# A graph and expert layer on one core: expert groups of 3, 4, 4, 4, 4, 3, 3 tiles instead of 4, 4, 4, 4, 3, 3, 3

## The diff under test

The first group has three tiles, and tile 3 goes to the second. Its aggregation moves behind the projections of the first group and behind its first layer; the aggregation of tile 4 moves into the group. Two function tables of ScalarE are loaded earlier, the low part of expert 0's weights is cut later, and the buffers of the residual rows are counted from tile 3. The first group stands outside the loops of all engines, the loops run over groups 1 to 3.

```diff
-SIZES = (4, 4, 4, 4, 3, 3, 3)
+SIZES = (3, 4, 4, 4, 4, 3, 3)
+FIRST = SIZES[0]
...
-EVAC_TURNS = {13: 0, 20: 1, 26: 2}
+EVAC_TURNS = {13: 0, 20: 1, 27: 2}
...
 # ScalarE
             load_weights(2)
+            load_table(ACT.Gelu, 0)
             agg_high(0, 2)
...
             load_weights(3)
-            agg_low(TG - 1)
-            agg_high(0, 3)
-            for t in range(TG):
+            load_table(ACT.Sqrt, 1)
+            for t in range(FIRST):
                 deviation(0, t)
                 norm(0, t)
...
-            agg_low(TG)
             softmax(0)
+            agg_low(FIRST)
             weights_high(2)
...
-            with act.Fori(1, 3) as g:
+            with act.Fori(1, 4) as g:
                 group(g, True, True)
-            for g in range(3, NG):
+            for g in range(4, NG):
...
 # VectorE
             agg_cut(0, 2)
+            weights_low(0)
             add_agg(2)
             mlp(0)
-            agg_sum(TG - 1, ags[:, TG - 1, :])
-            agg_own(0, 3, ags[:, 3, :])
             residual(0, 0)
-            agg_cut(0, 3)
             residual(0, 1)
             scales(0, 0)
             residual(0, 2)
             scales(0, 1)
-            add_agg(3)
-            one_hot(TG, 0)
-            residual(0, 3)
+            x2_cut(0, 0)
             scales(0, 2)
-            x2_cut(0, 0)
-            scales(0, 3)
-            for t in range(1, TG):
+            for t in range(1, FIRST):
                 x2_cut(0, t)
...
 # TensorE
             agg_transpose(0, 0)
-            agg(TG - 1, 0)
...
             mlp(0)
             project_agg(2)
-            agg(TG - 1, 1)
-            for t in range(3):
+            agg(FIRST, 0)
+            for t in range(FIRST):
                 project_mlp(t)
-            agg_transpose(0, 3)
-            project_agg(3)
-            project_mlp(3)
-            agg(TG, 0)
-            for t in range(TG):
+            for t in range(FIRST):
                 x2_transpose(0, t)
             layer1(0, 0)
             route(0)
-            agg(TG, 1)
+            agg(FIRST, 1)
...
-            with pe.Fori(0, 3) as g:
+            group(0, True, True)
+            with pe.Fori(1, 4) as g:
                 group(g, True, True)
```

More of the change, by code:

```diff
@@ L210, in lo_of, with slot_of @@
             return wlo0[:, :, :, :] if e == 0 else wlo[:, e - 1, :, :, :]
+        def slot_of(q, t):
+            return (sum(SIZES[1:q]) + t) % 2 if isinstance(q, int) and q else t % 2
         def base_of(q, t, i):
@@ L215, in base_of @@
                 return bs0[:, t - 2, i, :]
-            return bs[:, (first(q) + t) % 2 if isinstance(q, int) else t % 2, i, :]
+            return bs[:, slot_of(q, t), i, :]
         B = [ctx.enter_context(nc.psum_tensor(f"bank{i}", [128, 512], f32)) for i in range(8)]
@@ L298, in first @@
         def first(q):
-            return sum(SIZES[:q]) if isinstance(q, int) else q * TG
+            return sum(SIZES[:q]) if isinstance(q, int) else q * TG - (TG - FIRST)
         def cols(q):
@@ L414, in _ @@
                     sp.wait_ge(S["fb_over"], 1)
-                if BASE_TURN <= t < BASE_TURN + TG:
+                if BASE_TURN <= t < BASE_TURN + FIRST:
                     load_first(t - BASE_TURN)
@@ L423, in next_base @@
             def next_base(tile):
-                sp.wait_ge(S["bs_used"], tile - (3 if tile < TG + 2 else 1))
-                load_base(tile, tile % 2)
-            for tile in (TG, TG + 1):
+                sp.wait_ge(S["bs_used"], tile - (FIRST - 1 if tile < FIRST + 2 else 1))
+                load_base(tile, (tile - FIRST) % 2)
+            for tile in (FIRST, FIRST + 1):
                 next_base(tile)
-            sp.wait_ge(S["mp_ps"], TG)
+            sp.wait_ge(S["mp_ps"], FIRST)
             for k in range(XT):
@@ L675, in agg_high @@
                     .then_inc(S["mt_hi"], 1)
-            for t in range(NT + 2):
+            for t in range(NT + 3):
                 if EARLY <= t < NT:
                     kv_high(t)
-                if t >= 2:
+                if 2 <= t < NT + 2:
                     kv_deviation(t - 2)
@@ L759, in load_weights, with load_table @@
                 act.dma_start(wraw[:, e - 1, :, :, :], wffn_d[:, e, :, :, :]).then_inc(S[f"w_in{e}"], 16)
+            def load_table(function, at):
+                act.activation(lg2[:, 0, at:at + 1], epsc[:P, :], function)
             load_weights(1)
             load_weights(2)
+            load_table(ACT.Gelu, 0)
             agg_high(0, 2)
+            n = cols(0)
             for c in range(2):
                 act.wait_ge(S["g_ps"], c + 1)
-                act.activation(t2[:, c, :], H2P[c][:, 0:GN], ACT.Gelu, bias=cm[:, c:c + 1]).then_inc(S["g_act"], 1)
+                act.activation(t2[:, c, 0:n], H2P[c][:, 0:n], ACT.Gelu, bias=cm[:, c:c + 1]).then_inc(S["g_act"], 1)
             act.wait_ge(S["g_act"], 2)
-            act.activation(gT[:, 0, :, :], t2[:, :, :], ACT.Copy).then_inc(S["g_hi"], 1)
+            act.activation(gT[:, 0, :, 0:n], t2[:, :, 0:n], ACT.Copy).then_inc(S["g_hi"], 1)
             load_weights(3)
-            agg_low(TG - 1)
-            agg_high(0, 3)
-            for t in range(TG):
+            load_table(ACT.Sqrt, 1)
+            for t in range(FIRST):
                 deviation(0, t)
@@ L778, in _ @@
                     load_weights(t + 3)
-            x2_high(0, 3)
+            x2_high(0, FIRST - 1)
+            load_weights(6)
             load_weights(7)
@@ L1062, in agg_own @@
                 else:
-                    dve.wait_ge(S[f"bs_in{(first(q) + t) % 2 if isinstance(q, int) else t % 2}"], 32 * ((first(q) + t) // 2) if isinstance(q, int) else q * 64 + t // 2 * 32)
+                    tiles_in = (sum(SIZES[1:q]) + t) // 2 + 2 if isinstance(q, int) else (q - 1) * 2 + (t // 2 + 2)
+                    dve.wait_ge(S[f"bs_in{slot_of(q, t)}"], tiles_in * 32)
                 dve.wait_ge(S["agg_evac"], first(q) + (t + 2))
@@ L1178, in _ @@
             agg_own(0, 1, ags[:, 1, :])
-            one_hot(TG - 1, 1)
+            one_hot(FIRST, 1)
             dve.wait_ge(S["bn_sd"], 1)
@@ L1199, in _ @@
             agg_own(0, 2, ags[:, 2, :])
-            weights_low(0)
             dve.wait_ge(S["wm_ps"], 1)
@@ L1344, in _ @@
                 dve.wait_ge(S[f"win_in{k}"], (NT + 3 - k) // 4 * 16)
-            one_hot(TG, 1)
             weights_low(1)
             cut_low("l1", 0, 0)
+            softmax(0)
             agg_add(1, 0)
-            one_hot(TG + 1, 0)
-            softmax(0)
+            one_hot(FIRST + 1, 0)
             router_weights(0)
+            link(dve.tensor_scalar(wT[:, :], ident[0:96, :], 0.0, None, ALU.mult))
             weights_low(2)
@@ L1415, in _ @@
             group(0, True, True)
-            with dve.Fori(1, 3) as g:
+            with dve.Fori(1, 4) as g:
                 group(g, True, True)
-            for g in range(3, NG):
+            for g in range(4, NG):
                 group(g, g < NG - 1, g < NG - 2)
@@ L1680, in x2_transpose @@
                 if alone(q):
-                    pe.wait_ge(S["mt_lo"], mt_count(q, X_AT[t]) - 1)
+                    pe.wait_ge(S["mt_lo"], mt_count(q, x_at(q, t)) - 1)
                 else:
```

## The program it belongs to

```python
xn = layernorm(x)
x = x + gcn(xn) + mix(xn)        # gcn: gather rows by src, segment-sum by dst; mix: linear attention, then an MLP with gelu
f = layernorm(x)
w = softmax(f @ Wr + br)         # 8 experts, all of them used for every node
h = relu(bn1(einsum('bfd,edh->bfeh', f, W1) + b1))
h = relu(bn2(einsum('bfeh,ehk->bfek', h, W2) + b2))
y = einsum('bfeh,ehd->bfed', h, Wo) + bo
x = x + einsum('bfed,fe->bfd', y, w)
```

## Baseline

| | |
|---|---|
| median of 3 runs | 797.78 us (796.5 to 801.84) |
| profiled execution | 795.22 us, span 793.5 us |
| PE busy | 715.3 us (90%) |
| POOL (GpSimd) busy | 498.0 us (63%) |
| DVE busy | 504.8 us (64%) |
| ACT busy | 430.1 us (54%) |
| gathers, L501 | 450, 1049 ns each |
| chain that ended last | POOL 41%, PE 33%, issue 15% |

### One profiled run, no edit

One profiled execution on the slowest core, in us unless ns is written; L12 is line 12 of the kernel. 1 busy time (PEld: TensorE's weight loads), 2 busy tenths in 40 slices (PEclk: granted clock), 3 DMA queues, 4 the chain that ended last, 5 costly groups with the idle time before them and its releaser, 6 DMA issues.

```text
span 793.5 us, 12655 instructions
## 1 busy us (share of the span) xinstructions
PE 715.3 (90%) x4190; PEld 604.7 (76%) x4190; DVE 504.8 (64%) x1059; ACT 430.1 (54%) x710; POOL 498.0 (63%) x493
## 2 busy tenths in 40 slices
PE   1677999677898979999899999999999999989896
PEld 1555777464676858888788888888899999989896
DVE  7988977674568546656566566665656556645544
ACT  2975433244565535654556545665555656656663
POOL 7116777777778877777777777777277767710000
PEclk9956999898899999999999999999999999999999
DMA  9738667578333353343543334433334444300000
GB/s 316 281 97 263 187 194 228 186 245 311 93 102 105 96 166 115 106 116 106 166 129 108 108 105 158 126 107 114 89 98 121 126 140 120 111 24 1 21 2 17
DMA packets 52481, 105.19 MB, mean 133 GB/s; under 512 B 13217, under 2 KB 29363, under 8 KB 52240
## 3 DMA queue, kind: packets, MB, share of 16 engines
q0 software_dynamic: 22608, 62.29, 26.9%
q1 hardware_dynamic: 28816, 36.79, 13.9%
q10 hardware_dynamic: 1008, 5.51, 1.8%
HBM read 88.21 MB, written 19.62 MB: 136 GB/s over the span
## 4 chain that ended last, share of the span: by engine, by line
POOL 41%; PE 33%; issue 15%; DVE 5%; DMA 4%; ACT 1%; POOLq 0%; ACTq 0%; SPq 0%; DVEq 0%
POOL G L501 40%; PE bank L1495 5%; PE bank L1658 3%; PE bank L1660 3%; PE bank L1659 3%; PE bank L1639 3%; PE bank L1640 3%; PE bank L1625 3%; PE bank L1645 3%; PE bank L1627 3%; PE bank L1626 3%; DMA G<-table_d,win 2%; DVE oneB L880 1%; DVE oneA L880 1%; POOL table_d L516 1%
## 5 line engine op out<-in xcount | busy, mean ns | idle before, releaser
L501 POOL DMA_INDIRECT G<-table_d,win x450 | 472.0, 1049 | 157.5 <-issue 134.7
L714 ACT ACTIVATE t<-bank,bnbi,bnsc 128x512 f32<-128x512 f32 (+2 forms) x224 | 155.9, 723 | 143.7 <-PE bank L1645 72.6
L1221 DVE TENSOR_TENSOR h<-t,h 128x1024 fp32r<-128x1024 f32 (+2 forms) x112 | 121.5, 1093 | 160.6 <-ACT h L724 160.4
L724 ACT ACTIVATE h<-t 128x1024 fp32r<-128x1024 f32 (+2 forms) x112 | 105.6, 950 | 56.4 <-PE bank L1660 56.0
L1495 PE MATMUL bank<-G,oh 128*128 128x512 f16 x450 | 114.2, 402 | 19.1 <-DMA G<-table_d,win 19.1
L1658 PE MATMUL bank<-whi,h 128*128 128x256 f32 (+1 forms) x400 | 114.2, 285 | 3.5 <-DVE acc L1318 3.5
L1659 PE MATMUL bank<-wlo,h 128*128 128x256 f32 (+1 forms) x400 | 112.9, 282 | 0.0
L1660 PE MATMUL bank<-whi,h 128*128 128x256 f32 (+1 forms) x400 | 112.8, 282 | 0.0
L1495 PEld LDWEIGHTS bank<-G,oh 128*128 128x128 f16 x450 | 59.8, 141 | 56.5 <-issue 22.6
L1625 PE MATMUL bank<-x2T,whi 128*128 128x512 f32 (+2 forms) x224 | 88.1, 393 | 0.9 <-DVE x2T L1238 0.9
L1627 PE MATMUL bank<-x2T,wlo 128*128 128x512 f32 (+2 forms) x224 | 82.7, 369 | 0.0
(11 more groups left out here) (240 smaller groups left out, 1186.9 us busy)
## 6 DMA issues: line engine op xcount, KB each, us to landing
G<-table_d,win POOLq DMA_INDIRECT x450, 2.8
xnT_d<-xT SPq DMA_DIRECT2D x25, 256.0 KB, 2.9
wraw<-wffn_in ACTq DMA_DIRECT2D x7, 768.0 KB, 8.0
gT<-xnT_d SPq DMA_DIRECT2D x4, 1024.0 KB, 5.9
xc_d<-x_in SPq DMA_DIRECT2D x1, 3200.0 KB, 16.7
bs<-xc_d SPq DMA_DIRECT2D x25, 128.0 KB, 2.3
bs<-self_d SPq DMA_DIRECT2D x25, 128.0 KB, 3.2
x_all<-x_in SPq DMA_DIRECT2D x3, 768.0 KB, 10.9
```

What stands on the lines that cost most here:

```text
L501: pool.indirect_dma_start(G[:, u, s, :], None, table_d, bass.IndirectOffsetOnAxis(ap=win[:, t, u * US + s, 0:1], axis=0),).then_inc(S[f"ga ...
L714: act.activation(buf[:, c, 0:n], banks[c][:, 0:n], ACT.Relu, bias=bnbi[:, l, e, c:c + 1], scale=bnsc[:, l, e, c:c + 1]).then_inc(S[name + ...
L724: act.activation(hi[:, 0, :, 0:n], buf[:, :, 0:n], ACT.Copy).then_inc(S[name + "_hi"], 1)
L1221: dve.tensor_tensor(hi[:, 1, :, 0:n], buf[:, :, 0:n], hi[:, 0, :, 0:n].bitcast(f32), ALU.subtract)\
```

## On the chip

Slower: a run takes 0.69% more time than it did.

The kernel after took 803.85 us (median of ten runs, 802.04 to 805.6), the kernel before 797.47 us in the same comparison: ratio 1.0069, 95% interval 1.0052 to 1.0085. The span went from 793.5 to 802.1 us. Busy times hardly moved: POOL 495.6 us (498.0 before), DVE 505.2 (504.8), ACT 429.8 (430.1), PE 720.3 (715.3). A gather took 1044 ns on the mean, before 1049. Three of the ten runs of the kernel before took 801.73 to 802.69 us and seven 796.5 to 798.64, while its profiled execution took 795.22, so the span grew by more than the median.

What follows compares the result with a forecast made beforehand. The prediction took GpSimd's unbroken gathers as the bound until 491.77 us, then TensorE alone: 491.8 + 85.2 = 577.0, plus 88.3 gives 665.3 against 667.75, about 2.4 us gained; forecast 795.4 us, range 788.5 to 800.5.

Steps and rivals of the forecast that it cites:

- The gathers are a floor: From 71 to 500 us GpSimd issues gathers without a break, waiting 0.9 us for TensorE; they bound until 491.77 us.
- That TensorE would idle inside the first group: In the first group, TensorE idles for the same gathers, ending what leaving out tile 3 saves ahead; no size given.
- The steps behind the floor: From half (16,1) at 491.8 us, 85.2 us to group 4 at 577.0, then 88.3 us to group 5 at 665.3.
- All behind it is the same: From group 5's start, at 667.75 us before the change, to the end, nothing changes.
- The gain of 2.4 us: With half (16,1) at expert 1 of the fourth group, group 5 starts at 665.3 instead of 667.75 us.
- The way to slower that was named: Splitting weights in a shorter first group lengthens some 67 gathers by 0.17 us: 11 us, 809 us; over 1% slower 0.06.

## Looking back

### Why the prediction was wrong

The main cause first: the change moved TensorE's sums of tile 3 to a later place in its program. Half a tile is nine gathers into one buffer, which is free again when TensorE has summed them. So the gathers for tile 4 had to wait for the two buffers that the sums of tile 3 free, 7.37 us at 171 us and 5.21 us at 188 us. The gathers set the pace until about 480 us (TensorE still waited 1.60 us for them at 477 us), so most of the delay reached the end: 8.6 us of span, 6.4 us of the median.

- **"The gathers are a floor which the diff doesn't move: their first issue, their order and their number stay." This is the step that failed.** Issue, order and number stayed indeed, but the moment at which each buffer comes free did not. The evidence that GpSimd waited only 0.9 us for TensorE described the old places of the sums; it said nothing of how much room they had. The room was small: with the sums of before, tile 4's gathers began at 164.07, and its buffer had been freed by a sum begun at 154.06 and over at 158.11, 6 us earlier. The new place of that sum was 168.52. That could have been read beforehand: the diff puts it behind the third projection, and in the trace before the sum behind that projection begins at 169.36.
- Shown by two runs. With the groups of four left as they were and only the sum of tile 3's first half put behind the third projection, GpSimd waited 6.72 us once, and the kernel took 802.64 us instead of 796.4. With the new groups of 3, 4, 4, 4, 4, 3, 3 and the sums of tiles 3 and 4 put ahead of the need for their buffers, tile 5's gathers started at 188.32 us (187.86 before the change, 200.13 after it), and the kernel took 798.03 us beside 795.83 for the kernel before, ratio 1.0018 (0.9998 to 1.0038). So the group sizes by themselves cost at most 0.4%, and the lateness of the gathers is the main loss. All six changed kernels fit this: tile 9's first gather came 2.35 to 12.0 us later than before the change, the span was 1.3 to 11.4 us longer, and the two figures of a kernel were never more than 1.5 us apart.
- Moving one sum isn't enough, since the buffers hang together in a chain. With the first half of tile 3 back alone, the wait for the second grew to 12.59 us and the kernel took 805.96 us; with both back it moved on to the next tile, 6.99 us at its first gather, and the kernel took 801.86 us (796.4 us before in both cases).
- **That TensorE would idle inside the first group, since its three tiles of work wait for the same gathers: right in kind.** From 200 to 296 us TensorE was busy 79.63 us (86.77 before). The earlier start of the first group, 179.96 us against 188.34, bought nothing.
- **The steps behind the floor: right.** From the second half of tile 16, summed at expert 1 of the fourth group, to the next group it was 85.9 us with a wait of 0.64 us in it, so 85.2 without (forecast 85.2), and 88.4 us for the group of four that prepares three (forecast 88.3). All of them simply came some 12 us late: 503.52 against 491.8, 677.75 against 665.3. "All behind it is the same" missed by 1.4 us: from group 5's start to the end it is 802.1 - 677.75 = 124.4 us, before 793.5 - 667.75 = 125.8, since a wait of 2.33 us for the last tile's gathers fell away.
- **The gain of 2.4 us: mis-sized as well.** It took the second half of tile 16 as the one that binds. In the new order the half that waits is an earlier one, the second half of tile 15, at the end of a group: with the new groups and the sums put ahead of the need it was summed at 471.11 after a wait of 0.70 us, and TensorE needs 497.50 - 471.11 = 26.4 us from there to the second half of tile 16. The gathers of tile 15's second half still began 2.97 us late in that run (454.98 against 452.01 before the change). Even with these taken off, the second half of tile 16 would stand at about 494.5 us (an estimate from these rows) and not at 491.8, so the gain of 2.4 us is used up.
- **The way to slower that was named**, gathers made longer by the weights' splitting in a shorter first group, which was to give 809 us: not so. From 200 to 296 us a gather took 75.15 / 69 = 1.09 us after and 75.89 / 67 = 1.13 us before. Slower it became, but by waiting and not by longer gathers.

The profile draws a gather as 0.96 us (the median), which is too short to plan a buffer by. The Trainium skill, "Perfetto Trace Analysis", section "DMA Instruction — SWDGE (GPSIMD)", says that such an interval ends when the last descriptor has been written, and not when the data have moved. The trace agrees: the gathers' median time from issue to landing was 2.9 us in the kernel before (2.7 to 6.8) and 3.9 us after the change (3.3 to 4.3); it was 3.9 us too in the run with the new groups and the sums on time, so it doesn't account for the loss. A half's buffer is thus taken from its first gather until its ninth has landed and nine matmuls (2.1 to 4.1 us in all) have read it.

### What to carry to other kernels

An engine that never waits for a buffer is not one that can't be made to: before a consumer is moved, find what its end frees, and compare its new end with the time at which the producer wants the buffer. Where a producer that runs without a break sets the pace, each of its waits is lost until something else binds (here waits of 12.6 us became 8.6 us of span), so sums that free buffers go first, and work that only starts the next stage earlier goes behind them. If one such wait is mended, look at the next buffer in the chain, for the wait may only have moved.

### What had not been expected of the hardware

A part of the delay came back. At tile 5's first gather the kernel after was 200.13 - 187.86 = 12.3 us late, at tile 9's 300.72 - 291.78 = 8.9 us: the 72 gathers between took 100.6 us after and 103.9 us before, with waits for buffers included. This goes with the group sizes and not with the lateness: in all five kernels with the new groups these gathers took 100.2 to 101.9 us (one long wait for a buffer taken off where the sums were on time), and in the kernel with the old groups and one sum late they took 103.4 us. TensorE had more idle time in that stretch; what made the gathers shorter was not tried.
